# Graph network layer: dense tiles for the gathers of layers 1 and 2, lane numbers in PSUM, spread spare rows, one addition of counts for four tiles

### What does this kernel compute?

```python
# after the first layer, x = x + L0(relu(layernorm(x)), ...)
def _fast_rgcn_layer(x, src, tgt, edge_type, W_r, root_r, bias_r):
    N, d = x.shape
    R = W_r.shape[0]                                  # 16
    seg = tgt * R + edge_type
    msg = x[src]
    agg = segment_sum(msg, seg, N * R).reshape(N, R, d)
    cnt = segment_sum(ones, seg, N * R).reshape(N, R, 1)
    agg = agg / clip(cnt, 1.0, None)
    return einsum('nrd,rdo->no', agg, W_r) + x @ root_r + bias_r

# x = x + three of these, relu between them
```

### Which lines change?

- Layers 1 and 2 gather dense tiles, cut from the sorted edges without regard to blocks: 1664 (TE) for each layer, in 416 groups of four, into a ring of eight groups. A tile that holds edges of two blocks is used twice. The products still run over 440 groups of four (tile, block) pairs; ScalarE copies the four tiles of a group from the ring into `staged` first. The issue of a layer's 1664 gathers on GpSimd is written out in full, with indices kept in `rowi` from one stage on; a gather waits for a count that SyncE steps.
- A new stage behind the message stage makes the tables of these pairs (`loc`, `typ`, `row`, `maps`, `parts`, `frees`, `rowi`) from the inputs; ScalarE no longer writes three of them in the message stage.
- In layer 1 VectorE copies the product for the next table out of PSUM and ScalarE issues its store (before: ScalarE and SyncE).
- The weighted one-hots, and in layer 0 the one-hot `node`, compare with lane numbers held in PSUM (`lanes`); `node` is made by four instructions instead of one. In layer 0 `ps_r` has one buffer instead of two.
- Spare records hold row 16p in lane p instead of row 0 in all lanes.
- Counts of four tiles are multiplied into one window and added by one VectorE instruction instead of four.
- The first product of a window overwrites its 128 columns; the clearing covers the other columns only. Half of `acc` is cleared by GpSimd.

```diff
@@ prologue
-                    e.memset(tail[:, ROW:ROW + 1], 0.0).then_inc(s_tail, 1)
+                    e.iota(tail[:, ROW:ROW + 1], [[1, 1]], base=0, channel_multiplier=R,
+                           allow_small_or_imprecise_dtypes=True).then_inc(s_spread, 1)
@@ message stage, VectorE (the four calls of add_counts(k) become one)
-                                at = counts[:, bass.ds(block16[k], R)]
-                                e.tensor_tensor(at, at, ps_c[:, k, :], ALU.add).then_inc(s_cadd, 1)
+                                at = sums[:, bass.ds(block16, G * R)]
+                                e.tensor_tensor(at, at, ps_c[:, :], ALU.add).then_inc(s_cadd, 1)
@@ message stage, ScalarE
-                            e.activation(loc[:, tiles], here[h1][:, :], ACT.Copy)
-                            e.activation(row[:, tiles], late[h1][:, :, ROW - WORDS], ACT.Copy)
-                            e.activation(typ[:, tiles], kind[h1][:, :], ACT.Copy).then_inc(s_tab, 1)
@@ message stage, TensorE
-                            for k in range(G):
-                                mm = e.matmul(ps_c[:, k, :], node[h][:, k, :], hott[h][:, k, :], start=True, stop=True)
+                            clear_window(e, ps_c[:, R:])
+                            for k in range(G):
+                                place = bass.ds(slot[k - 1], R) if k else slice(0, R)
+                                mm = e.matmul(ps_c[:, place], node[h][:, k, :], hott[h][:, k, :], start=k == 0, stop=True,
+                                              skip_group_check=True)
@@ new stage (cut: its loads, its TensorE work, the wide steps of VectorE)
+            def pieces(e, field, signal):
+                for j in range(T // CH):
+                    clear_window(e, px[j][:, :])
+                    for n in range(NCH):
+                        lo, hi = max(n * P, j * CH), min(n * P + SPAN, (j + 1) * CH)
+                        if lo < hi:
+                            mm = e.matmul(px[j][:, lo - j * CH:hi - j * CH], field[:, n, :], hot[:, n, lo - n * P:hi - n * P],
+                                          start=False, stop=True, skip_group_check=True)
+                    mm.then_inc(signal, 1)
...
+                    with e.Else():
+                        for n, a in enumerate((dst, src, edge_type)):
+                            e.dma_start(ints[:, n, 0:NCH - 1, :], a[0:(NCH - 1) * P * P].rearrange("(c t l) -> t c l", t=P, l=P))\
+                             .then_inc(s_in, 16)
...
+                    for j in range(T // CH):
+                        cols = slice(j * CH, (j + 1) * CH)
+                        e.wait_ge(s_blk, j + 1)
+                        then_wait(e.tensor_scalar(blk_d[:, cols], px[j][:, :], float(NB - 1), float(P), ALU.min, ALU.mult))
+                        slot = blk_d[0:32, cols].rearrange("p (g k) -> p g k", k=G)
+                        then_wait(e.tensor_tensor(maps[0:32, cols].rearrange("p (g k) -> p g k", k=G), slot,
+                                                  slot[:, :, 0:1].broadcast_to([32, CH // G, G]), ALU.subtract))
+                        e.tensor_scalar(maps[0:1, cols], px[j][0:1, :], float(NB - 1), float(R), ALU.min, ALU.mult)
+                        e.scalar_tensor_tensor(out=tileof[:, cols], in0=blk_d[:, cols], scalar=-1.0 / P, in1=iotat[:, cols],
+                                               op0=ALU.mult, op1=ALU.add).then_inc(s_used, 1)
+                    for n in range(NCH):
+                        wide = min(SPAN, T - n * P)
+                        ins = e.tensor_scalar(hot[:, n, 0:wide], tileof[:, n * P:n * P + wide], tiles[:, n:n + 1], None, ALU.is_equal)
...
+                    pieces(e, dstf, s_dst)
...
+                    pieces(e, typf, s_typ)
+                    e.wait_ge(s_typd, T // CH)
+                    pieces(e, rowf, s_pair)
@@ sum stage and layers, TensorE
-                            clear_window(e, ps_a[h][:, :])
+                            clear_window(e, ps_a[h][:, P:])
                             e.wait_ge(s_hot, G0 + g + 1)
-                            e.wait_ge(s_got[b], (16 * G) * (i + 1))
+                            if dense:
+                                e.wait_ge(s_staged, g + 1)
+                            else:
+                                e.wait_ge(s_got[b], (16 * G) * (i + 1))
                             for k in range(G):
-                                mm = e.matmul(ps_a[h][:, bass.ds(slot[k], P)], got[b][:, k, :], hotw[h][:, k, :],
-                                              start=False, stop=True, skip_group_check=True)
+                                rows = (staged[h] if dense else got[b])[:, k, :]
+                                mm = e.matmul(ps_a[h][:, bass.ds(slot[k], P) if k else slice(0, P)], rows, hotw[h][:, k, :],
+                                              start=k == 0, stop=True, skip_group_check=True)
@@ layers 1 and 2, SyncE
+                        def tile_group(j, i, b):
+                            if not (isinstance(j, int) and j < RB - LEAD):
+                                pairs_done = e.value_load(frees[0:1, bass.ds(j + LEAD - RB, 1)], min_val=1, max_val=GROUPS)
+                                e.wait_ge(s_prod, pairs_done + G0)
+                                e.sem_inc(s_free, 1)
+                            e.wait_ge(s_got[b], (16 * G) * (i + 1))
+                            e.sem_inc(s_landed, 1)
@@ layers, ScalarE
-                            wait(e, s_st[0], 16 * (g - 1))
-                            e.activation(yst[h][:, :], ps_y[h][:, :], ACT.Copy).then_inc(s_ya, 1)
+                            if not dense:
+                                wait(e, s_st[0], 16 * (g - 1))
+                                e.activation(yst[h][:, :], ps_y[h][:, :], ACT.Copy).then_inc(s_ya, 1)
...
+                            if dense:
+                                e.wait_ge(s_ya, g + 1)
+                                settle(e)
+                                wait(e, s_st[0], 16 * g)
+                                settle(e)
+                                e.dma_start(ynext[bass.ds(m * P, P), bass.ds(quarter * 512, 512)], yst[h][:, :])\
+                                 .then_inc(s_st[0], 16)
...
+                        def stage(g, h):
+                            need = e.value_load(flat_parts[:, bass.ds(3 * g + 2, 1)], min_val=1, max_val=TE // G)
+                            place = window_values(e, 33, g, (RT - 1) * P)
+                            wait(e, s_prod, G0 + g - 1)
+                            e.wait_ge(s_landed, need)
+                            settle(e)
+                            for k in range(G):
+                                ins = e.activation(staged[h][:, k, :], ring[:, bass.ds(place[k], P)], ACT.Copy)
+                            ins.then_inc(s_staged, 1)
@@ layers, GpSimd
-                        rounds(e, GROUPS, 2 * DEEP, group)
+                        if not dense:
+                            rounds(e, GROUPS, 2 * DEEP, group)
+                            return
+                        for j in range(TE // G):
+                            wait(e, s_free, j - RB + 1)
+                            for k in range(G):
+                                place = (j % RB * G + k) * P
+                                e.indirect_dma_start(
+                                    out=ring[:, place:place + P], out_offset=None, in_=yrows,
+                                    in_offset=bass.IndirectOffsetOnAxis(ap=rowi[:, j * G + k:j * G + k + 1], axis=0))\
+                                 .then_inc(s_got[j % RB], 16)
@@ layers, VectorE
-                                ins = e.tensor_scalar(hotw[b % 2][:, k, :], iota[:, 0:P], loc[:, tile], wgt[:, tile],
+                                ins = e.tensor_scalar(hotw[b % 2][:, k, :], lanes[:, :], loc[:, tile], wgt[:, tile],
                                                       ALU.is_equal, ALU.mult)
...
+                            if dense and ahead:
+                                e.wait_ge(s_yp, g + 1)
+                                wait(e, s_st[0], 16 * (g - 1))
+                                e.tensor_copy(yst[b % 2][:, :], ps_y[b % 2][:, :]).then_inc(s_ya, 1)
```

More of the change, by code:

```diff
@@ L201, in gnn_kernel @@
         zerob = sb("zerob", [1, G * P], BF16)
+        RB = 2 * DEEP
+        RT = RB * G
+        LEAD = RB // 2
+        assert TE % (RB * G) == 0
         blk_d = sb("blk_d", [P, T])
@@ L209, in gnn_kernel @@
         typ = sb("typ", [P, T])
-        counts = sb("counts", [P, NB * R])
+        sums = sb("sums", [P, (NBP + G) * R])
+        counts = sums[:, 0:NB * R]
         wgt = sb("wgt", [P, T])
@@ L213, in gnn_kernel @@
                     enumerate((nc.vector, nc.scalar, nc.tensor, nc.gpsimd, nc.sync))}
+        s_sc = [sem(f"records_scattered{h}") for h in range(2)]
+        s_stored = [sem(f"messages_stored{h}") for h in range(2)]
+        gathered = [[sem(f"rows{n}_gathered{b}") for b in range(RB if n else DEEP)] for n in range(LAYERS)]
```

(72 more changed lines are left out.)

228 lines of the change are left out of this document (193 added, 35 removed).

### What does the profiler show before the change?

The page is one execution under the profiler, slowest core; times in us unless marked ns, Lnnn a source line. Parts: engine busy times, 40 slices in busy tenths (PEclk is TensorE's granted clock), DMA queues, the critical chain, the costliest instruction groups (busy, mean ns, idle before and its releaser), DMA issues. The chain is left out here.

```text
span 10697.7 us, 240672 instructions
## 1 busy us (share of the span) xinstructions
PE 7913.1 (74%) x43300; PEld 5363.9 (50%) x43301; DVE 5956.7 (56%) x17970; ACT 3710.7 (35%) x11494; POOL 7001.0 (65%) x7295
## 2 busy tenths in 40 slices
PE   2688889888899977777777677777777455555554
PEld 2567667666676445555555444444444333333333
DVE  6877778777897566666666433333333233333332
ACT  4688888888101433333333222222222000000000
POOL 3577777777100057777777577777777577777775
PEclk7799999999999988888888777777777555555555
DMA  7533333332577744444444544444444422221225
GB/s 206 149 75 75 75 75 76 75 75 71 142 188 206 282 134 103 102 102 103 102 102 102 87 106 104 104 105 104 105 104 102 56 52 52 52 52 52 52 52 84
DMA packets 1044477, 1083.81 MB, mean 101 GB/s; under 512 B 470715, under 2 KB 801016, under 8 KB 1031603
## 3 DMA queue, kind: packets, MB, share of 16 engines
q0 software_dynamic: 225280, 456.18, 21.2%
q1 hardware_dynamic: 687892, 559.67, 17.8%
q10 hardware_dynamic: 131231, 67.13, 2.5%
HBM read 566.94 MB, written 521.79 MB: 102 GB/s over the span
## 5 line engine op out<-in xcount | busy, mean ns | idle before, releaser
L1861 POOL DMA_INDIRECT got<-relation_products,idx x5280 | 5057.3, 958 | 1811.4 <-issue 1420.0
L1969 PE MATMUL ps_a<-hotw,got 128*128 128x128 f32 x10560 | 2253.7, 380 | 1913.0 <-DMA got<-relation_products,idx 1643.8
L1969 PEld LDWEIGHTS ps_a<-hotw,got 128*128 128x128 f32 x10560 | 1915.0, 272 | 2426.3 <-issue 2426.3
L1167 POOL DMA_INDIRECT messages_by_src_block<-msg,pos x1760 | 1735.0, 986 | 617.0 <-issue 529.8
L1884 DVE TENSOR_TENSOR acc<-acc,ps_a 128x512 f32 x880 | 604.4, 687 | 1922.5 <-PE ps_a L1969 1917.5
L1958 PE MATMUL ps_y<-wl,hT 128*128 x1760 | 1405.6, 893 | 0.0
L1884 DVE TENSOR_TENSOR acc_odd<-acc_odd,ps_a 128x512 f32 x440 | 302.6, 688 | 1485.5 <-PE ps_a L1969 1478.4
L1875 DVE TENSOR_SCALAR hotw<-iota,loc,wgt 128x128 f32<-128x128 f32 x3520 | 987.2, 363 | 12.0 <-PEq L185 12.0
L1804 ACT ACTIVATE idx<-row 128x8 int32 (+1 forms) x666 | 138.4, 208 | 2176.1 <-PE ps_a L1969 2162.0
L237 PE MATMUL ps_a<-zerob,onesb 1*128 1x512 bf16 x1760 | 814.8, 463 | 94.7 <-issue 69.9
L1823 ACT ACTIVATE yst<-ps_y 128x512 f32<-128x512 f32 x880 | 525.4, 597 | 830.9 <-PE ps_y L1958 585.1
(11 more groups left out here) (261 smaller groups left out, 13388.7 us busy)
## 6 DMA issues: line engine op xcount, KB each, us to landing
relation_products<-yst SPq DMA_DIRECT2D x880, 256.0 KB
relation_products<-yst SPq DMA_DIRECT2D x100, 1024.0 KB, 4.0
got<-relation_products,idx POOLq DMA_INDIRECT x5280, 2.5
rec<-edges_by_dst_block SPq DMA_DIRECT2D x1760, 33.5 KB
msg<-messages_by_src_block SPq DMA_DIRECT2D x880, 64.5 KB, 2.0
msg<-messages_by_src_block ACTq DMA_DIRECT2D x880, 64.5 KB, 2.0
edges_by_dst_block<-rec SPq DMA_DIRECT2D x103, 536.0 KB, 3.6
messages_by_src_block<-msg,pos POOLq DMA_INDIRECT x1760
```

The lines of the kernel that those rows point to most:

```text
L1167: e.indirect_dma_start(out=msgs, out_offset=bass.IndirectOffsetOnAxis(ap=pos[h][:, k:k + 1], axis=0), in_=msg[h][:, k, :], in_offset=None, ...
L1861: e.indirect_dma_start(out=got[b % DEEP][:, k, :], out_offset=None, in_=yrows, in_offset=bass.IndirectOffsetOnAxis(ap=idx[b // 2][:, at:at ...
L1969: mm = e.matmul(ps_a[h][:, bass.ds(slot[k], P)], got[b][:, k, :], hotw[h][:, k, :], start=False, stop=True, skip_group_check=True)
```

### How fast was the old version?

| what | us |
|---|---|
| median of 3 runs (10701.33 to 10704.11) | 10703.91 |
| profiled execution | 10699.42 |
| its span in the profile | 10697.7 |
| POOL busy | 7001.0 (65%) |
| PE busy | 7913.1 (74%) |
| DVE busy | 5956.7 (56%) |
| ACT busy | 3710.7 (35%) |

### What did the forecast say?

GpSimd's issue of indirect DMAs was taken to bound the three relational layers. The sum 10704 - 240 - 110 - 40 + 75 = 10389 us, likeliest 10385 us, range 10270 to 10520 us.

### What happened to the run time?

The kernel now needs 3.2% more time.

The changed kernel takes 11046.9 us (median of three, 11044.8 to 11051.4) against 10703.9 us: 1.032 of the time before, 95% interval 1.030 to 1.035. It is slower, and lies far above the range of 10270 to 10520 us.

A forecast was written before the change was run, and what follows sets the result against it.

The forecast's parts named there:

- fewer gathers: Layers 1 and 2: dense tiles take 96 gathers out of each, at 1.25 us in all per gather, 240 us off.
- uncrowded ends of the layers: Ends of layers 0, 1 and 2, where spare tiles read one row in all lanes: about 110 us given back.
- small gains: Lane numbers in PSUM 20 us, fewer message stage instructions 15 us, clearing the sums 5 us: 40 us off.
- a new stage: Added on the path: some 50 VectorE steps and 50 TensorE products, wider ones and loads, estimated at 75 us.
- a fixed handover of 15 us: Ends of layers 0 and 1: 15 us left at each for the handover, out of 52 and 60 us.
- Lane numbers in PSUM: Layer 0: gathers take 975 ns against 948; lane numbers in PSUM may give back half of it, 20 us.
- layer 0's excess: Layer 0's gathers take 975 ns against 948; half of this was forecast to come back, 20 us.
- The message stage: Message stage, where GpSimd also sets the pace: fewer instructions give back 15 us.
- Clearing fewer columns: Clearing of fewer columns in the windows: claimed to be worth nothing here.
- The rival named for the other side: Layer 1: ScalarE's loads, store waits and copies set a 5.5 us period, new stage 150 us: about 10760 us; slower 0.04.

### Why was the prediction wrong?

The forecast was 10385 us, faster by 3%, from this sum: fewer gathers -240, uncrowded ends of the layers -110, small gains -40, a new stage +75. The measured time is 11046.9 us, 3.2% slower.

**The main cause.** The changed kernel makes the whole table of relation products, 98 blocks, once more ahead of layer 1 and once more ahead of layer 2. GpSimd, which sets the pace of the layers, stands still for 378 and 380 us there, where it stood still for 35 and 36 us before. With the changed kernel sent through the short branch again (made to cover the last two blocks instead of the last one) it took 10350.1 us, 697 us less, and the pauses were 27 and 29 us. With the long branch forced in the kernel before and nothing else changed, that one took 11414.2 us, 707 us more.

**The step that failed** is one that the prediction did not have. It took the work between two layers as a fixed handover of 15 us, so the long pauses were put at nothing. (Even the short handover is dearer: GpSimd waited 24 us for it in the old layers once the crowd was gone.) In the kernel that work is a branch on a number that the change moves. The quarter parts of the next table are counted off at one a group, and a part may only be made when its block's sums are complete; the flag asks whether all 388 parts of 97 blocks were made in the 440 groups. Worked out from the destinations of the inputs, with groups counted from 0: tiles that begin at their block's edge use 1707 of the 1760 places, a group begins with the last block at group 424, and the count is full, 388, at group 428; the last group is 439. Dense tiles use nearly all places; the parts of block 96 are allowed only from group 438 on, and the count ends at 386. The runs bracket that number: asked for 388 the flag took the long branch, asked for 384 the short one. Two quarter parts short of 388, and the fallback is all 98 blocks, twice. The 13 groups of spare tiles at the end of the old loop looked like waste (and their gathers were), but the first two of them were also the slack in which the count caught up.

**What the profile before could have told.** Its page had 100 stores of 1024 KB into the table, 98 + 1 + 1. That is the sign of a branch that takes its short side, and the price of the long side stood beside it: the stage that makes the first table ran 98 blocks in 432 us, and the pause came to 380 us.

**The rest of the sum.** Outside the two pauses the changed kernel is 335 us shorter than before, and the forecast, 10385 us, is 35 us from the 10350.1 us of the kernel with the short branch. That nearness is in part luck: the message stage missed by 32 us on the slow side, while the gathers of layer 0, the new stage and the clearing missed by 16 to 35 us each on the fast side. By terms:

- 96 fewer gathers in each of two layers, forecast 240 us at 1.25 us each: the price is right. Layers 1 and 2 take 2076 us each for 1664 gathers, 1.248 us apiece, and the only idle time left before a gather is its own issue. No run has the dense tiles alone; against the kernel with only the spread rows, the two layers are 260 us shorter from first to last gather (2204.5 and 2208.1 us there), of which the lane numbers are 14 us.
- Ends of the layers crowded by 128 lanes that read one row, forecast 110 us: right in cause and near in size. The spread rows alone made the kernel before 98.6 us faster, and the longest landing of a gather fell from 19.9 to 3.2 us.
- Lane numbers in PSUM, forecast 20 us as half of layer 0's excess: 29.6 us when undone alone, 18 in layer 0 and 14 in the other two layers, for which nothing was forecast. Layer 0's gathers fell from 975 to 944 ns in all, 31 ns or 55 us for 1760 gathers. Lane numbers in PSUM are 12 ns of it; the other 19 ns fit the one instruction that made `node` from two SBUF operands, beside which every gather of over 1.1 us (up to 1.46 us) ran in a stretch of 1400 us in the middle of the old layer 0, and which is now four compares. That part is read from the trace and not from a run of its own.
- The new stage, forecast 75 us: the stretch that holds it grew by 48 us, with some 5 us given back there by clearing the sums on two engines at once, so about 54 us. The steps had been priced at 0.6 us like those of the prologue; many of VectorE's took 0.2 to 0.3 us.
- The message stage, forecast 15 us faster: 17 to 18 us slower. Undoing the counts part gave back 8 us and brought GpSimd's idle time between scatters to that of before (569.6 us against 569.1, where it had been 581.6). Fewer VectorE instructions bought nothing: GpSimd had waited only 36 us for VectorE in the whole stage, and TensorE got a clearing and products that may only begin after it. The other 9 us are not waits but longer scatters (1742 us in all against 1734); what makes them longer stays open.
- Clearing fewer columns, forecast as worth nothing: 16.5 us in the sum stage, where TensorE was busy for 550.0 of 550 us at a granted clock of 1.00 before the change. The prediction looked at the layers, where GpSimd's own issue sets the pace, and not at the other stage that the same line runs in.

**The rival named for the other side** was ScalarE: its copies, register loads and waits for stores would stretch layer 1's groups to 5.5 us. It did not happen. GpSimd's idle time in layer 1 ends on its own issue alone, and 440 groups in 2076 us are 4.72 us each. So the time ended on the slower side for another reason than the one that was given for it.

**The compares and the gathers beside them.** With the lane numbers put back in SBUF the gathers of layer 0 took 956 ns in the mean, with them in PSUM 944 ns. The Trainium skill, "SBUF — State Buffer", section "Who interferes with whom", says that `tensor_scalar` can enter a two-port mode of VectorE, that such an instruction contends with GpSimd for a shared port pair, and that an indirect DMA seen to stall beside it is GpSimd short of port time for its descriptors. The direction agrees; the size here is 12 ns of 944. The compare itself went from 362 to 404 ns when its lane numbers moved to PSUM. The Trainium skill, "VectorE: DVE Perf Modes", section "Why PSUM operands drop a tier", says that a PSUM operand rules the two-port mode out and leaves fp32 at the single rate; the trace agrees that it is dearer, but it is far from twice.

### What carries over to other kernels?

Ahead of pricing what a change removes, list the branches whose condition is worked out from data that the change lays out anew, and put the numbers of this input into them; counts of large DMAs on the page (98 + 1 + 1) show which side a branch takes now. Idle places and spare rounds at the end of a loop may be the slack of something that lags behind it. A fallback should make good what is missing (two quarter parts), and not all of it.

### What did the runs show of the hardware?

- An indirect gather whose 128 descriptors all name the same 512 B row landed after up to 19.9 us; with 128 different rows the most was 3.2 us, and the median over all gathers was 2.5 us in either case. A crowd of such gathers held up other DMAs too: ScalarE waited 24 us for a 256 KB store to land, against at most 0.6 us in mid-layer. During the crowd the DMA engines showed up to 94% busy at half of the usual GB/s (48 against 104), so a high DMA share is no proof of much data.
- The issue of an indirect gather costs GpSimd 944 ns and 0.30 us of idle time whether it stands in a loop or is written out 1664 times: 1.248 us each in both forms, when nothing else holds it up.
- In layer 0 of the kernel before, the 407 gathers that ran beside a 686 ns `tensor_tensor` with two SBUF operands took 1018 ns in the mean and up to 1.46 us; the 687 others took 950 ns.
- The message stage showed a lower granted clock of TensorE after the change. Windows 1000:2400 of before, after, and the run with the counts put back (length, busy time and count of PE, PEld, DVE, ACT, POOL, then granted clock, DMA share, GB/s):

```profile
1000.00:2400.00 1400.00, 1238.95 (x11230) 960.13 (x11227) 1113.20 (x4281) 1189.91 (x4009) 1052.97 (x1070) 0.95 0.31 75
```
```profile
1000.00:2400.00 1400.00, 1264.54 (x11403) 987.90 (x11401) 1063.94 (x3452) 1121.36 (x3184) 1048.21 (x1062) 0.89 0.32 75
```
```profile
1000.00:2400.00 1400.00, 1266.85 (x11199) 1012.25 (x11200) 1108.00 (x4271) 1116.14 (x3200) 1054.23 (x1068) 0.88 0.31 75
```

The three runs with the old message stage showed 0.92 to 0.95 there and took 2303.2 to 2305.8 us from first to last scatter. The three with the new one showed 0.89 to 0.91 and took 2319.9 to 2321.2 us. With the counts put back, but the three copies of ScalarE still gone, it was 0.88 and 2311.8 us. So the lowest clock does not go with the longest stage. What lowered the clock is not settled, and no run shows that it is behind the 9 us that stay open.
